# Two graph-attention layers on one core: tiles of layer 0 turned by TensorE, layer 1 in chunks of one head

## The chip, the core and the metric

One NeuronCore of a Trainium2 chip runs the whole program in one launch. TensorE (PE in profiles) multiplies, VectorE (DVE) and ScalarE (ACT) do element work, GpSimd (POOL) does element work and starts transfers, SyncE (SP) starts transfers only. The metric is the device time of one execution in microseconds (us). Times of the kernel before: 5212.3 us in the median of three runs, 5207.23 to 5238.38.

## The reference

`x` is 8192 x 128, `adj` is an 8192 x 8192 matrix of int32 zeros and ones. Both layers normalise the rows of x, apply relu, attend over the same `adj`, and add the result to x. Layer 0 has 2 heads of 64 values, layer 1 has 8 heads of 16. Cut to what matters:

```python
# layer 0; layer 1 is the same with 8 heads, one weight matrix and an elu at the end
h = jnp.maximum(_layernorm(x), 0.0)
s1, s2 = (h @ W1.T + b1) . a1,  (h @ W2.T + b2) . a2      # per node and head
e = leaky_relu(s1[:, None, :] + s2[None, :, :], 0.2)
att = softmax(where(adj == 1, e, -9e15), axis=1)
x = x + einsum('ijh,jhc->ihc', att, h @ W3.T + b3)
```

The exponential of a leaky relu of a sum splits into two products: where s1[i] + s2[j] is positive the weight is a function of i times a function of j, and where it is negative it is another such product. So each kernel makes two 0/1 masks over (j, i), one of the edges with a positive sum ("plus") and one of the others ("minus"), and multiplies them with value vectors that are already scaled by their function of j. A value vector is held as three bf16 parts whose sum is the f32 value (PARTS = 3), together with a column of ones that gives the denominator.

## The kernel before, in words

The program has five stages, each closed by a barrier of all engines (`phase_over`): a prologue for layer 0 (layer norm, projections, value parts in the table `Xt`), the main part of layer 0, a prologue for layer 1, the main part of layer 1, and a closing elementwise pass (`fin_`).

**Layer 0** goes through 16 chunks of 512 rows i. A chunk needs `adj` turned to (j, i). GpSimd loads pieces of 512 x 1024 of `adj` as bf16 (L799) into two slots, SyncE turns each with four transposing transfers (L764) into `adjT`, GpSimd shrinks the turned piece to fp8 by another transfer (L806), and SyncE stores it to DRAM for layer 1 (L768). A group is two blocks of 128 columns j for both heads: ScalarE computes the sign mask as a very steep sigmoid (L652), VectorE multiplies it with the turned adjacency (L711) and subtracts it from it for the minus mask (L714), and TensorE takes each 128 x 128 mask tile as weights and streams 195 columns of values (L747). A sweep of 32 groups fills eight PSUM banks. ScalarE and VectorE copy them out (L669), and GpSimd combines and divides (L827 to L842).

**Layer 1** reads the stored fp8 adjacency. It goes through 8 chunks of 1024 rows, four times, two heads at a time. A group is four blocks of j. ScalarE makes the sign mask of one head and a part of the other's (L933), VectorE the rest by a comparison (L973), VectorE ands both with the adjacency as int32 words (L983), and TensorE multiplies the two masks and the adjacency itself with 102 columns each (L1017): the minus sums come from the difference. Four mask slots (`SLOTS`) of two heads and four adjacency slots of two groups decouple the engines. At the end of a chunk ScalarE copies eight banks out (L945), and GpSimd combines, divides and stores (L1081 to L1100) while the next chunk runs.

Every engine runs its instructions in the order written; semaphores are the only ties between engines. No planner decides anything.

Of the kernel before, what the change touches and what calls it, by code (L numbers as in the profile page):

```python
# [35 lines left out]
GJ0 = 2  # L36
GJ1 = 4
SLOTS = 4
S0 = 2
AHEAD0 = 1  # L40
AHEAD = 2
SHARED = (3, 5, 7, 9, 11, 13)
WIDE = 2
# [4 lines left out]
def gat_kernel(nc, x, adj, W1, b1, W2, b2, W3, W3T, b3, a, Ww, WwT, Wb, aw, ab, ident_in, out):  # L48
# [7 lines left out]
    NG0 = NB // GJ0  # L56
    NG1 = NB // GJ1
# [3 lines left out]
    with ctx:  # L61
# [20 lines left out]
        ident = sb("ident", [P, P], f32)  # L82
        ones = sb("ones", [P, P], f32)
        minus1 = sb("minus1", [P, NB], f32)
        minus_half = sb("minus_half", [P, NB], f32)
        thr = sb("thr", [P, NB, H1], f32)
# [9 lines left out]
        WORK = 22656  # L96
# [52 lines left out]
        nat = [r.take(bf16, IB, JP * P) for _ in range(S0)]  # L149
        adjT = [r.take(bf16, JP, CH) for _ in range(S0)]  # L150
        mplus = [[r.take(bf16, GJ0, CH) for _ in range(H0)] for _ in range(SLOTS)]
        mminus = [[r.take(bf16, GJ0, CH) for _ in range(H0)] for _ in range(SLOTS)]
        small = [r.take(fp8, JP, CH) for _ in range(2)]
        s1bc0 = r.take(f32, H0, CH)
        stage0 = r.take(f32, IB, H0, 2 * PARTS * K0)

        r = Region(0, WORK, work)
        adj8 = [r.take(fp8, WIDE, JP, CH) for _ in range(SLOTS)]
        mask8 = [r.take(fp8, 2, WIDE, GJ1, CH) for _ in range(SLOTS)]
        s1bcA = [r.take(f32, CW) for _ in range(2)]  # L160
        s1bcD = r.take(f32, CW)
        stage1 = r.take(f32, IW, 3 * 2 * PARTS * K1)
        ep = r.take(f32, IW, 2, K1)
        ep2 = r.take(f32, IW, 2, K1)

        w0 = sb("w0", [P, H0, PARTS * K0], f32)
# [4 lines left out]
        flag1 = r.take(f32, IW, 2)  # L171
        rec1 = r.take(f32, IW, 2)
        agg_sb = r.take(f32, IW, 2, HD1)
# [4 lines left out]
        r = Region(0, SLOTS * 2 * WIDE * JP * CH // 4, work)  # L178
# [5 lines left out]
        bank = [ctx.enter_context(nc.psum_tensor(f"bank{i}", [P, 512], f32)) for i in range(8)]  # L184
# [30 lines left out]
        consts = sem("consts")  # L215
        weights_in_psum = sem("weights_in_psum")
# [168 lines left out]
        def pro_dve(p):  # L385
# [57 lines left out]
            for q in range(4):  # L443
# [13 lines left out]
                nc.vector.tensor_scalar(thr[:, bl, 0:H], s2v, -1.0, None, ALU.mult)  # L457
# [9 lines left out]
        def pro_act(p):  # L467
# [21 lines left out]
            for g in range(LG + 4):  # L489
                if g < LG:  # L490
                    squares(g)
                if g == 2 and p.l == 0:
                    for l in range(2):
                        weights_act(l)
                if g == 3:
# [85 lines left out]
        def norm_last():  # L581
# [44 lines left out]
        nat_in = [sem(f"nat_in{s}") for s in range(S0)]  # L626
        transposed = [sem(f"transposed{s}") for s in range(S0)]
        shrunk = [sem(f"shrunk{s}") for s in range(S0)]
        mask_stored = [sem(f"mask_stored{s}") for s in range(2)]
        s1bc_in = [sem(f"s1bc_in{h}") for h in range(H0)]  # L630
        side_ready0 = [sem(f"side_ready0_{h}") for h in range(H0)]
# [4 lines left out]
        bank_free0 = [sem("bank_free0_act"), sem("bank_free0_dve")]  # L636
        stage_free0 = sem("stage_free0")
        x_chunk_in = sem("x_chunk_in")
        x1_ready = sem("x1_ready")
        x1_stored = sem("x1_stored")  # L640
        pool_step0 = sem("pool_step0")
        X0 = Xt[:, 0:NB * H0 * 2 * PARTS * K0].rearrange("p (b h t k) -> p b h t k", h=H0, t=2, k=PARTS * K0)

# [4 lines left out]
        def side0(c, k, h):  # L648

            act.wait_ge(masks_free0, at(c, NG0, k + 1))  # L650
            for j in range(GJ0):
                last = nc.scalar.activation(mplus[k % SLOTS][h][:, j, :], s1bc0[:, h, :], ACT.Sigmoid, scale=STEEP,  # L652
                                            bias=steep_s2[:, k * GJ0 + j, h:h + 1])
            last.then_inc(side_ready0[h], 1)

        def s1_load0(c, h):
            act.dma_start(s1bc0[:, h, :], s1row0[c, h].unsqueeze(0).to_broadcast([P, CH])).then_inc(s1bc_in[h], 16)

        def copy_out0(c, who):

            eng, copy = (act, nc.scalar.copy) if who == 0 else (dve, nc.vector.tensor_copy)
            eng.wait_ge(stage_free0, at(c, IB, IB))
            for n in range(4):
                i, h = 2 * who + n // 2, n % 2
                if 4 * who + n < 7:
                    eng.wait_ge(sums_ready0, at(c, 7, 4 * who + n + 1))
                else:
                    eng.wait_ge(masks_free0, at(c, NG0, NG0 + SLOTS))
# [587 lines left out]
```

## Time and profile before

| | |
|---|---|
| median of the runs | 5212.3 us |
| span of the profiled execution, first to last instruction | 5220.0 us |
| main part of layer 0 (164 to 2310 us) | 2146 us |
| prologue of layer 1 (2310 to 2470 us) | 160 us |
| main part of layer 1 (2470 to 5158 us) | 2688 us |
| closing pass (5158 to 5220 us) | 62 us |
| busy share of the span: PE, DVE, ACT, POOL | 78%, 83%, 75%, 30% |

For the profiled execution the profile gives the span and no separate total, so its own time is taken as this span of 5220.0 us; it lies within the runs' spread. A row of operations shows output and inputs, tile shape and count, then the time in which any of them ran and the mean duration of one; instructions of one engine overlap a little, so the mean times the count is more than the busy time. `work` is the one large SBUF buffer from which most tiles are cut.

### The profile page before, as it was taken

What the parts mean: (1) busy time and instruction counts of PE and PEld (TensorE: products, weight loads), DVE (VectorE), ACT (ScalarE), POOL (GpSimd) and SP (SyncE); (2) the same over time, 40 slices, a digit from 0 to 9 for tenths busy, and PEclk for the clock granted to TensorE, in tenths of its full rate; (3) what the DMA queues carried; (4) which work ended last, traced back from release to release, by engine and by line L of the source; (5) the groups of instructions that cost most, each with busy time, mean ns of one, the idle gap of its engine ahead of it and who ended that gap; (6) DMA issues with size and microseconds to landing.
All of it is one profiled execution on the core that took longest, in us unless ns stands there. A gap on an engine that the chain in (4) does not pass through costs nothing.

```text
span 5220.0 us, 159565 instructions
## 1 busy us (share of the span) xinstructions
PE 4093.7 (78%) x66018; PEld 3949.2 (76%) x66018; DVE 4349.2 (83%) x5383; ACT 3911.2 (75%) x4917; POOL 1542.5 (30%) x1663
## 2 busy tenths in 40 slices
PE   4577776777677777763989898988989898988894
PEld 2577776777667677752989898988889898888884
DVE  7566666676666666688999999999999999999997
ACT  4566666566566566655998898999998898988894
POOL 6133333333333333346121313132221313131221
PEclk7788889898899898886999999999999999999897
DMA  1999999999999999991333333333333333333336
GB/s 36 160 198 198 200 197 187 191 206 197 190 198 195 192 198 200 189 186 60 112 119 115 117 116 117 120 114 124 110 121 113 117 116 117 120 114 122 104 120 164
DMA packets 794190, 766.28 MB, mean 147 GB/s; under 512 B 555742, under 2 KB 614368, under 8 KB 793504
## 3 DMA queue, kind: packets, MB, share of 16 engines
q1 hardware_dynamic: 692696, 516.52, 41.9%
q0 software_dynamic: 90032, 213.67, 23.9%
q10 hardware_dynamic: 10786, 25.63, 1.5%
q8 instruction: 601, 9.85, 0.8%
q14 instruction: 75, 0.61, 0.0%
HBM read 604.38 MB, written 84.21 MB: 132 GB/s over the span
## 4 chain that ended last, share of the span: by engine, by line
DVE 29%; DMA 26%; SPq 13%; issue 11%; PE 10%; ACT 6%; POOL 4%; POOLq 1%; DVEq 1%; ACTq 0%
DMA work<-work 20%; DVE work L973 18%; SPq L764 12%; PE bank L1017 8%; DVE work L983 8%; ACT work L933 6%; DMA work<-s_rows 2%; DMA adjT<-work 2%; DMA x_dram<-x_in 1%; POOL work L381 1%; DVE work L436 1%; PE bank L573 1%; DVE Xt L440 1%; PE bank L747 0%; DMA work<-agg_dram 0%
## 5 line engine op out<-in xcount | busy, mean ns | idle before, releaser
L1017 PE MATMUL bank<-Xt,work 128*128 128x102 bf16 x49152 | 2393.6, 212 | 336.4 <-DVE work L983 265.6
L1017 PEld LDWEIGHTS bank<-Xt,work 128*128 128x128 fp8e4 x49152 | 2358.4, 99 | 371.7 <-issue 363.9
L933 ACT ACTIVATE work<-work,steep_s 128x1024 fp8e4<-128x1024 f32 x2240 | 2345.5, 1145 | 158.0 <-PE bank L1017 151.6
L747 PE MATMUL bank<-Xt,work 128*128 128x195 bf16 x16384 | 1597.3, 262 | 596.9 <-DVE work L714 592.7
L747 PEld LDWEIGHTS bank<-Xt,work 128*128 128x128 bf16 x16384 | 1520.9, 104 | 673.3 <-issue 644.9
L652 ACT ACTIVATE work<-work,steep_s 128x512 bf16<-128x512 f32 x2048 | 1310.1, 712 | 784.2 <-PE bank L747 707.6
L973 DVE TENSOR_SCALAR work<-work,thr 128x1024 fp8e4<-128x1024 f32 x1856 | 1436.3, 833 | 82.8 <-DMA work<-s_rows 80.0
L711 DVE TENSOR_TENSOR work<-work 128x1024 bf16<-128x1024 bf16 x1024 | 755.0, 777 | 692.2 <-DMA work<-work 679.4
L983 DVE TENSOR_TENSOR work<-work 128x1024 int32<-128x1024 int32 x1024 | 1239.8, 1251 | 8.4 <-ACT work L933 7.1
L714 DVE TENSOR_TENSOR work<-work 128x1024 bf16<-128x1024 bf16 x1024 | 752.8, 775 | 0.0
L1081 POOL TENSOR_TENSOR work<-work 128x816 f32<-128x816 f32 x32 | 87.8, 2744 | 1980.2 <-ACT work L945 1980.2
L799 POOL DMA_DIRECT2D work<-in_adj x126 | 98.5, 782 | 1217.2 <-DMA work<-work 1058.9
L945 ACT COPY work<-bank 128x306 f32<-128x306 f32 x256 | 84.4, 451 | 106.9 <-PE bank L1017 106.9
L381 POOL TENSOR_TENSOR work<-work 128x256 f32<-128x256 f32 x128 | 109.4, 873 | 64.2 <-ACT work L509 43.1
L1098 POOL TENSOR_TENSOR x_in<-work,minus 128x16 f32<-128x16 f32 x32 | 117.4, 3670 | 5.7 <-POOL work L1097 5.7
L806 POOL DMA_DIRECT2D work<-work x128 | 69.4, 542 | 96.6 <-DMA adjT<-work 66.1
L573 PE MATMUL bank<-wcat,work 128*128 128x132 f32 (+1 forms) x256 | 44.8, 352 | 66.5 <-DVE work L446 66.4
L573 PEld LDWEIGHTS bank<-wcat,work 128*128 128x128 f32 x256 | 43.3, 255 | 67.7 <-DVE work L446 67.7
L1083 POOL TENSOR_TENSOR work<-work 128x544 f32<-128x544 f32 x64 | 89.5, 1399 | 11.4 <-POOL work L1083 5.7
L1087 POOL TENSOR_TENSOR work<-work,Ci 128x136 f32<-128x136 f32 x64 | 79.0, 1253 | 7.7 <-POOL work L1087 7.7
L829 POOL TENSOR_TENSOR w<-work 128x390 f32<-128x390 f32 x60 | 73.9, 1232 | 11.0 <-POOL work L828 11.0
L436 DVE TENSOR_TENSOR work<-work,Xt 128x520 f32<-128x520 f32 (+1 forms) x64 | 59.3, 929 | 15.6 <-ACT Xt L519 15.0
(106 smaller groups left out, 1384.3 us busy)
## 6 DMA issues: line engine op xcount, KB each, us to landing
work<-adjT SPq DMA_DIRECT2D x256, 1024.0 KB, 5.8
work<-in_adj POOLq DMA_DIRECT2D x128, 1024.0 KB, 10.2
work<-work POOLq DMA_DIRECT2D x128, 512.0 KB, 11.9
adjT<-work SPq DMA_DIRECT2D x128, 512.0 KB, 6.1
work<-s_rows SPq DMA_DIRECT2D x32, 512.0 KB, 3.9
work<-s_rows ACTq DMA_DIRECT2D x32, 512.0 KB, 6.4
work<-work SPq DMA_TRANSPOSE x512, 6.6
work<-s_rows ACTq DMA_DIRECT2D x32, 256.0 KB, 7.1
```

The lines of the kernel that those rows point to most:

```text
L381: pool.tensor_tensor(o[:, :, :, t, 0:HD], Vv.rearrange("p b (h d) -> p b h d", h=H), bc(bexp[:, bl, 0:H, t], HD), ALU.mult)
L573: last = nc.tensor.matmul(bank[t % 4][:, b * p.VW:(b + 1) * p.VW], hT[:, (2 * t + b) * P:(2 * t + b + 1) * P], wcat[p.l][:, 0:p.VW], start ...
L652: last = nc.scalar.activation(mplus[k % SLOTS][h][:, j, :], s1bc0[:, h, :], ACT.Sigmoid, scale=STEEP, bias=steep_s2[:, k * GJ0 + j, h:h + 1])
L711: nc.vector.tensor_tensor(m, m, m0, ALU.mult).then_inc(plus_ready0, 1)
L714: nc.vector.tensor_tensor(mminus[k % SLOTS][h], m0, mplus[k % SLOTS][h], ALU.subtract).then_inc(minus_ready0, 1)
L747: last = nc.tensor.matmul(bank[n][:, t * PARTS * K0:(t + 1) * PARTS * K0], m[k % SLOTS][h][:, j, i * P:(i + 1) * P], X0[:, b, h, t, :], st ...
L764: sync.dma_start_transpose(adjT[s][:, :, i * P:(i + 1) * P], nat[s][:, i, :]).then_inc(transposed[s], 16)
L933: last = nc.scalar.activation(mask8[k % SLOTS][:, h, :, j, :], s1, ACT.Sigmoid, scale=STEEP, bias=steep_s2[:, k * GJ1 + j, w.h + h:w.h + h ...
L973: last = nc.vector.tensor_scalar(mask8[k % SLOTS][:, 1, :, j, :], s1bcD.rearrange("p (a n) -> p a n", a=WIDE), thr[:, k * GJ1 + j, w.h + 1 ...
L983: nc.vector.tensor_tensor(m, m, m0, ALU.bitwise_and).then_inc(mask_ready, 1)
L1017: last = nc.tensor.matmul(bank[i][:, n * M1:(n + 1) * M1], mask, X1[:, b, o:o + M1], start=b == 0 and n == 0, stop=b == NB - 1 and n == 2, ...
L1098: chain(pool.tensor_tensor(rec1, ep[:, :, :, HD1], minus1[:, 0:IW * 2].rearrange("p (i h) -> p i h", h=2), ALU.pow))
```

## The change

Layer 0: pieces of `adj` are loaded as fp8 into three slots. TensorE turns them: a 128 x 128 tile is the weight, a bf16 identity (`ident16`) is streamed, and the turned tile lands in PSUM; eight such products are a pair of blocks, which ScalarE copies as fp8 into `ring`, a buffer of 96 blocks. The turning of a later chunk is spread over the sweeps: one pair in each group from the third sweep on, two in the first two sweeps. The transposing transfers and the shrinking transfers are gone; SyncE stores from the ring. A sweep now covers one head, a group four blocks of j: ScalarE makes two sign masks, VectorE two, and VectorE makes the plus and the minus mask with an and and a xor on int32 words. VectorE folds the three parts when it empties a bank, so GpSimd combines shorter rows.

Layer 1: a chunk is one head by 2048 rows, of which there are 32, each of 16 groups of four blocks. ScalarE makes two or three of the four sign masks of a group by a table (`ACT_BLOCKS`), VectorE the others with a comparison of two operations, and one and for the group. The products with the adjacency alone are made for all eight heads at once, for two of the sixteen row tiles in each chunk, 408 columns wide. A chunk uses five of the eight banks in rotation. VectorE folds the banks, combines after each chunk and divides after every eighth; GpSimd has no work in this stage. An adjacency slot holds one group, of which there are three.

```diff
-GJ0 = 2
+GJ0 = 4
-WIDE = 2
+ADJ_SLOTS = 3
+NAT_SLOTS = 3
+RING = 96
+ACT_BLOCKS0 = 2
+T_LAG = 3
+ACT_BLOCKS = (2, 3, 2, 3, 2, 2, 3, 2, 2, 3, 2, 3, 2, 2, 3, 2)
+WIDE = 4
...
+            for j in range(ACT_BLOCKS0, GJ0):
+                last = nc.vector.tensor_scalar(plus0[G % SLOTS][:, j, :], s1bc0[sweep % 2], -STEEP,
+                                               steep_s2[:, g * GJ0 + j, h:h + 1], ALU.mult, ALU.is_le, saturate=False)
+            last.then_inc(side_dve0, 1)
...
+            nc.vector.tensor_tensor(plus, plus, m0, ALU.bitwise_and).then_inc(plus_ready0, 1)
+            dve.wait_ge(plus_ready0, G + 1)
+            nc.vector.tensor_tensor(minus, plus, m0, ALU.bitwise_xor).then_inc(minus_ready0, 1)
...
+            def turn(u):
+                if u >= 1:
+                    pe.wait_ge(t_copied, u)
+                piece = u // PIECE_PAIRS
+                pe.wait_ge(nat_in[piece % NAT_SLOTS], 16 * (piece // NAT_SLOTS + 1))
...
+            nc.scalar.copy(ring[:, slot:slot + 2, :].rearrange("p j n -> p (j n)"), psum[:, 6 * 512:8 * 512],
+                           saturate=False).then_inc(t_copied, 1)
...
+            def load(piece):
+                pool.wait_ge(t_in_psum, (piece - NAT_SLOTS + 1) * PIECE_PAIRS)
+                nat_load(piece)
...
+            for c in range(NCH):
                 for q in range(NP):
+                    if c + 1 < NCH:
+                        load((c + 1) * NP + q)
+                    if c >= 1 and q < IB:
+                        norm(c - 1, q)
...
+                    if G >= ADJ_SLOTS:
+                        sync.wait_ge(group_done, G - ADJ_SLOTS + 1)
+                        adj_load(G)
...
+                for j in range(ACT_BLOCKS[g], GJ1):
+                    last = nc.vector.tensor_scalar(mask8[G % SLOTS][:, :, j, :], s1, -STEEP, steep_s2[:, g * GJ1 + j, h:h + 1],
+                                                   ALU.mult, ALU.is_le, saturate=False)
+                last.then_inc(side_dve, 1)
+                dve.wait_ge(adj_in[G % ADJ_SLOTS], 16 * (G // ADJ_SLOTS + 1))
+                dve.wait_ge(side_act, G + 1)
+                dve.wait_ge(side_dve, G + 1)
...
+                nc.vector.tensor_tensor(m, m, m0, ALU.bitwise_and).then_inc(mask_ready, 1)
...
+            sync.wait_ge(agg_ready, NW)
+            sync.dma_start(aggchunk[NW - 1], agg_view).then_inc(agg_stored, 16)
```

VectorE in layer 1 before, two groups (L973 the comparison, L983 the and):

```order
L973 TENSOR_SCALAR work<-work,thr 128x2x512 x4
L983 TENSOR_TENSOR work<-work 128x1024 x2
L973 TENSOR_SCALAR work<-work,thr 128x2x512 x3
L983 TENSOR_TENSOR work<-work 128x1024 x2
```

VectorE in layer 1 of the changed kernel, the second to fifth group of a chunk (L997 the comparison, L1005 the and, L1009 a fold out of PSUM, L1041 and L1042 the first part of the combination):

```order
L997 TENSOR_SCALAR work<-work,steep_s 128x4x512
L1005 TENSOR_TENSOR work<-work 128x2048
L1009 TENSOR_REDUCE work<-psum 128x170 x2
L997 TENSOR_SCALAR work<-work,steep_s 128x4x512 x2
L1005 TENSOR_TENSOR work<-work 128x2048
L1009 TENSOR_REDUCE work<-psum 128x170
L1009 TENSOR_REDUCE work<-psum 128x34
L1009 TENSOR_REDUCE work<-psum 128x136
L997 TENSOR_SCALAR work<-work,steep_s 128x4x512
L1005 TENSOR_TENSOR work<-work 128x2048
L1009 TENSOR_REDUCE work<-psum 128x136
```

Instructions are twice as wide, one and takes the place of two, and the folds of the chunk before stand between the groups of the next.

GpSimd in layer 0 of the changed kernel, from the last loads of one chunk to the second load of the next (L830 a load, L853 the load of x, L859 to L872 the combination of one row tile); before, a load (L799) and a shrinking transfer (L806) alternated, and a combination stood behind every second load:

```order
L830 DMA work<-in_adj 128x4x1024 x5
L853 DMA x_in<-in_x 128x4x128
L859 TENSOR_TENSOR work<-work,Ai 128x2x65
L860 TENSOR_TENSOR work<-work,Ci 128x2x65
L861 TENSOR_TENSOR w<-work 128x2x65
L864 TENSOR_SCALAR flag<-w 128x2
L865 TENSOR_TENSOR w<-sumV,flag 128x2x65
L867 TENSOR_TENSOR w<-w 128x2x65
L868 TENSOR_TENSOR rec<-w,minus 128x2
L869 TENSOR_TENSOR w<-w,rec 128x2x64
L872 TENSOR_TENSOR x_in<-x_in,w 128x128
L830 DMA work<-in_adj 128x4x1024
```

The second load of a chunk's pieces now stands behind the first combination, which waits for the sweep before to end.

## Rows read from the trace of the kernel before

**Rows 1.** Windows by stage: length, busy time per engine, granted clock, DMA share, GB/s.
```profile
164.00:2310.00 2146.00, 1596.95 (x16383) 1520.84 (x16384) 1464.18 (x2109) 1332.49 (x2111) 693.04 (x945) 0.90 1.13 195
2310.00:2470.00 160.00, 50.16 (x232) 32.98 (x229) 136.19 (x193) 73.37 (x149) 103.50 (x112) 0.66 0.31 89
2470.00:5158.00 2688.00, 2393.58 (x49152) 2358.39 (x49152) 2596.75 (x2879) 2423.06 (x2493) 629.11 (x465) 0.96 0.36 115
5158.00:5220.00 62.00, 0.00 (x0) 0.00 (x0) 34.53 (x32) 11.33 (x15) 15.23 (x15) 0.54 1.06 273
```

**Rows 2.** Waits, 164 to 2310 us: who waited for whom, total us, times, longest.
```profile
DVE work L711 <- DMA work<-work: 679.4, 126, 21.2
PE bank L747 <- DVE work L714: 592.7, 182, 57.7
```

**Rows 3.** DMA issues, 300 to 2200 us: count, KB each, median us to landing.
```profile
work<-in_adj POOLq DMA_DIRECT2D x113, 1024.0 KB, 10.2
work<-work SPq DMA_TRANSPOSE x452, 6.6
```

**Rows 4.** Timeline of layer 0, 1200 to 1216 us: start, length, engine, operation, count.
```profile
1206.14 2.56 ACT L652 ACTIVATE work<-work,steep_s 128x512 bf16<-128x512 f32 x4 [0.20 <-PE bank L747]
1206.89 1.28 DVE L711 TENSOR_TENSOR work<-work 128x1024 bf16<-128x1024 bf16 x2
...
1207.12 9.11 PE L747 MATMUL bank<-Xt,work 128*128 128x195 bf16 x104 [1.02 <-DVE work L714]
```

**Rows 5.** Costliest groups, copies out of PSUM: count, busy us, mean ns, idle before.
```profile
L945 ACT COPY work<-bank 128x306 f32<-128x306 f32 x256 | 84.4, 451 | 106.9 <-PE bank L1017 106.9
...
L669 DVE COPY work<-bank 128x390 f32<-128x390 f32 x64 | 31.5, 555 | 3.7 <-PE bank L747 3.7
```

**Rows 6.** Timeline of GpSimd, one combination in layer 0, its first and last instruction.
```profile
1191.06 0.84 POOL L827 TENSOR_TENSOR work<-work,Ai 128x390 f32<-128x390 f32 x1
...
1200.18 0.68 POOL L842 TENSOR_TENSOR x_in<-x_in,w 128x128 f32<-128x128 f32 x1 [0.18 <-POOL w L839]
```

**Rows 7.** Windows of layer 1, GpSimd busy in the first, idle in the second.
```profile
3978.00:4003.00 25.00, 15.49 (x263) 14.79 (x261) 25.00 (x24) 21.11 (x26) 19.65 (x15) 0.85 0.34 112
4010.00:4060.00 50.00, 50.00 (x1093) 50.00 (x1090) 47.64 (x57) 49.85 (x49) 0.00 (x0) 1.00 0.39 122
```

**Rows 8.** The same two windows, the comparisons of L973 alone: VectorE busy, count.
```profile
3978.00:4003.00 25.00, 14.98 (x16) 0.85 0.34 112
4010.00:4060.00 50.00, 24.68 (x36) 1.00 0.39 122
```

**Rows 9.** Timeline of layer 1, 5130 to 5154 us.
```profile
5129.20 14.66 ACT L933 ACTIVATE work<-work,steep_s 128x1024 fp8e4<-128x1024 f32 x14
...
5133.97 2.74 DVE L973 TENSOR_SCALAR work<-work,thr 128x1024 fp8e4<-128x1024 f32 x4
5136.62 2.36 DVE L983 TENSOR_TENSOR work<-work 128x1024 int32<-128x1024 int32 x2
5138.89 2.07 DVE L973 TENSOR_SCALAR work<-work,thr 128x1024 fp8e4<-128x1024 f32 x3
...
5139.12 8.98 PE L1017 MATMUL bank<-Xt,work 128*128 128x102 bf16 x192 [0.20 <-DVE work L983]
```

**Rows 10.** Line L402, one operation, 8 elements: ns minimum/median/maximum, first and last start.
```profile
L402 DVE TENSOR_SCALAR work<-work x16: 170/172/915, 6.7 to 2352.3; 128x8 f32<-128x8 f32 x16
```

**Rows 11.** Line L407, two operations in one instruction, 8 elements.
```profile
L407 DVE TENSOR_SCALAR work<-work x16: 171/892/1167, 11.2 to 2356.9; 128x8 f32<-128x8 f32 x16
```

**Rows 12.** DMA issues, 2600 to 5100 us.
```profile
work<-adjT SPq DMA_DIRECT2D x238, 1024.0 KB, 5.8
```

**Rows 13.** Timeline of VectorE behind layer 0.
```profile
2313.73 1.78 DVE L592 TENSOR_TENSOR work<-work,Ci 128x1560 f32<-128x1560 f32 x1
2315.54 1.79 DVE L597 TENSOR_TENSOR work<-work 128x1560 f32<-128x1560 f32 x1
```

**Rows 14.** Timeline of the closing pass, its first instruction on VectorE.
```profile
5165.71 1.23 DVE L1148 SCALAR_TENSOR_TENSOR work<-work 128x1024 f32<-128x1024 f32 x1 [12.63 <-DMA work<-agg_dram]
```

More of the change, by code:

```diff
@@ L148, in gat_kernel @@
         r = Region(0, WORK, work)
[L149 to L155, printed above, removed]
-        r = Region(0, WORK, work)
[L158 to L166, printed above, removed]
+        nat = [r.take(fp8, IB, JP * P) for _ in range(NAT_SLOTS)]
+        ring = r.take(fp8, RING, CH)
+        plus0 = [r.take(fp8, GJ0, CH) for _ in range(SLOTS)]
+        minus0 = [r.take(fp8, GJ0, CH) for _ in range(SLOTS)]
+        s1bc0 = [r.take(f32, CH) for _ in range(2)]
+        stage0 = r.take(f32, IB, H0, 2 * K0)
+        flag_last = r.take(f32, IB, H0)
+        r = Region(0, WORK, work)
+        adj8 = [r.take(fp8, WIDE, GJ1, CH) for _ in range(ADJ_SLOTS)]
+        mask8 = [r.take(fp8, WIDE, GJ1, CH) for _ in range(SLOTS)]
+        s1bc = [r.take(f32, CW) for _ in range(2)]
+        sums1 = r.take(f32, IW, 2, K1)
+        acc1 = r.take(f32, IW, H1, K1)
+        low1 = r.take(f32, IW, H1, K1)
+        w0 = sb("w0", [P, H0, 2 * K0], f32)
         flag0 = sb("flag0", [P, H0], f32)
@@ L182, in gat_kernel @@
         fin_e = [r.take(f32, FB, D) for _ in range(FS)]
-        bank = [ctx.enter_context(nc.psum_tensor(f"bank{i}", [P, 512], f32)) for i in range(8)]
+        psum = ctx.enter_context(nc.psum_tensor("psum", [P, 8 * 512], f32))
+        bank = [psum[:, i * 512:(i + 1) * 512] for i in range(8)]
         def bc(ap, n):
@@ L656, in s1_load0 @@
[L656 to L666, printed above, removed]
-                else:
-                    eng.wait_ge(masks_free0, at(c, NG0, NG0 + SLOTS))
-                copy(stage0[:, i, h, :], bank[4 * who + n][:, 0:2 * PARTS * K0]).then_inc(bank_free0[who], 1)
@@ new lines, in gat_kernel, with side0 @@
+        FIRST_TURNED = range(4)
+        def side0(G):
+            sweep, g = G // NG0, G % NG0
+            if g == 0:
+                act.wait_ge(s1bc_in[sweep % 2], 16 * (sweep // 2 + 1))
+            if G >= SLOTS:
+                act.wait_ge(masks_free0, G - SLOTS + 1)
+            for j in range(ACT_BLOCKS0):
+                last = nc.scalar.activation(plus0[G % SLOTS][:, j, :], s1bc0[sweep % 2], ACT.Sigmoid, scale=STEEP,
+                                            bias=steep_s2[:, g * GJ0 + j, sweep % H0:sweep % H0 + 1], saturate=False)
+            last.then_inc(side_act0, 1)
@@ L801, in shrink @@
-            def shrink(c, q, first):
-                s = q % S0
-                wait_alone(pool, transposed[s], at(c, 64 * NP // S0, 64 * (q // S0 + 1)))
-                if not (first and q < 2):
-                    wait_alone(pool, mask_stored[q % 2], at(c, 16 * NP // 2, 16 * (q // 2)))
-                pool.dma_start(small[q % 2], adjT[s]).then_inc(shrunk[s], 16)
+            def load(piece):
+                pool.wait_ge(t_in_psum, (piece - NAT_SLOTS + 1) * PIECE_PAIRS)
+                nat_load(piece)
```

683 lines of the change are left out of this document (337 added, 346 removed).

## The prediction

> **What bounds the kernel now.** I read the windows by stage first [rows 1], since the two layers have different limits. In layer 0 (2146 us) no engine is busy for more than 1597 us, but the DMA share is 1.13: the 16 DMA engines are full. The waits say the same: VectorE's mask products wait 679.4 us for the transposing transfers, and TensorE waits 592.7 us for VectorE behind them [rows 2]. When TensorE has work it runs 104 products of 195 columns in 9.11 us, 87.6 ns each [rows 4]; all 16384 at that pace are 1435 us. So layer 0 is bound by the path of load, turn and shrink, not by arithmetic.
>
> In layer 1 (2688 us) VectorE is busy for 2596.75 us [rows 1]. Its price list is in the timeline [rows 9]: a comparison of 1024 elements 0.67 us (2.74 for four less 2.07 for three), an and of 1024 words 1.18. A group needs 3.625 comparisons on average and two ands, 2.43 + 2.36 = 4.79 us, and 512 groups are 2450 us. The other 240 us come from GpSimd: while it combines, 25 us hold only 263 matmuls; while it rests, 50 us hold 1093 at a clock of 1.00 [rows 7]. The comparisons alone show why: 16 take 14.98 us with GpSimd busy, 0.94 each, and 36 take 24.68 without it, 0.69 each [rows 8].
>
> **Layer 0, part by part.** Removed: four transposing transfers and one shrinking transfer per piece, 128 pieces. What stays for DMA is the load, one store and small rows, so the full resource goes. Next in line is TensorE. The 16384 products of 195 columns stay; added are 8 per pair, 512 pairs, so 4096 products of 128 columns. The trace has 102 columns at 46.8 ns (8.98 us for 192 [rows 9]) and 195 at 87.6; the slope is 0.439 ns per column, so 128 cost 58.2 ns. Bounds are those two rows; the nearer is 102. Per group 32 x 0.0876 + 8 x 0.0582 = 3.27 us, and 512 groups are **1674 us**.
>
> This price is an observed rate, weight loads included. The Trainium skill, "TensorE: Matmul & The Clock Gate", section "Back-to-back issue gap", puts a stream of weight load and matmul at about 81 ns for 128 columns. By that the turning would be 332 us instead of 238, and the sum 94 us longer. The trace speaks against it, with 46.8 ns for 102 columns here, so I stay with the slope.
>
> Cover in layer 0: ScalarE has two sigmoids of 512 at 0.62 ((2.56 - 0.71)/3, with the 0.71 of a single one being 2.56 less three steps) [rows 4] and one copy of 1024 out of PSUM. 306 elements take 84.4/256 = 0.33 us [rows 5]; with 0.83 ns per further element (from 512 at 0.62 to 1024 at 14.66/14 = 1.05 [rows 9]) that is 0.93. Together 2.17 us per group. VectorE has two comparisons of 512 (0.67 less half its streaming, 0.38), an and and a xor of 512 words (bounded above by 0.64, the same bytes as bf16 in rows 4), two own waits of 0.1, and a fold of 390 every four groups (31.5/64 = 0.49 [rows 5]): 2.4 us. Both are under 3.27. TensorE turns a pair only when ScalarE has copied the pair before, which it does within the group, as 2.17 < 3.27. If ScalarE is late, TensorE waits in the middle of a group.
>
> Added on TensorE's path: a load's arrival. In steady state a slot comes round every three pieces, 12 groups or 39 us, against 10.2 us to land [rows 3]. At a chunk's start it is tight. GpSimd's second load stands behind the first combination, which waits for the sweep's first fold, some 2 us before the new chunk. A combination took 9.8 us from L827 to L842 [rows 6]; two instructions fewer and shorter rows leave 7 to 9. So the load is issued at 6 us, lands at 17, and is wanted after 4.5 groups, 14.7 us. I take 3.4 us for each of 15 chunks, **50 us**; the bounds are 0 and 10 us each. Start and drain are 20 us. Layer 0 comes to 1674 + 50 + 20 = **1744 us**, 402 less.
>
> **Between and behind.** The last chunk's normalisation on VectorE has three operations of 1560 elements at 1.8 us [rows 13], which become a third as wide, and loses two sums: 5 us, bounds 0 and 7. The prologue of layer 1 becomes 155 us. Behind layer 1, SyncE now waits for the last stored result before it starts the closing loads. VectorE folds, combines and divides alone there, about 3 + 1.3 + 12 us by the prices below, and the store follows, so **+20 us**: 82. Before, the first closing instruction came 7.7 us after the end of the products [rows 14], because loads ran beside GpSimd's last combination.
>
> **Layer 1, part by part.** GpSimd goes, so VectorE's undisturbed prices hold throughout. Per chunk (16 groups):
> - 26 comparisons of 2048. Two of 1024 are 1.34, the upper bound. An almost empty one lasts 0.17 [rows 10], one of 1024 lasts 2.07 - 2 x 0.67 = 0.73, so 0.55 ns per element; 0.67 + 0.56 = 1.23. Taken 1.25, sum 32.5 us.
> - 16 ands of 2048 words. Twice 1.18 is the upper bound 2.36. The second of a pair adds little fixed cost; taken 2.2, sum 35.2.
> - 16 own waits. The and now needs VectorE's own comparisons, where before the first and took ScalarE's half. A waiting instruction starts 0.03 us behind the end of the other [rows 13] instead of overlapping by 0.07: taken 0.15, sum 2.4.
> - Folds of 510 three times, 408 twice, 102 once. At 0.49 for 390 [rows 5] and 1.05 ns per further element they are 3.1 us.
> - The combination, three operations of 272, is 1.3; the division, five operations of some 2176 elements at 2.3 and two small ones, is 12 us each eighth chunk, 1.5.
>
> That is 76.0 us a chunk, 4.75 a group, and 32 chunks are **2432 us**. With start and the bank wait at each chunk's first group I take **2455**, 233 less.
>
> The others beside it, per chunk: ScalarE 38 sigmoids of 2048 at 1.05 + 0.85 = 1.90, 72.2 us; TensorE 64 x 46.8 + 8 x 181 ns (408 columns, by the slope) = 4.44 per group, 71.1 us. Adjacency: a slot is loaded when its group is multiplied and is wanted three groups later. The loop is 4.44 (product) + 5.8 to land [rows 12] + 2.2 (and) + 0.5 for three wakeups = 12.9 us, or 4.3 per group. All four lie within 10%, so little cover is left.
>
> **Sum.** 164 + 1744 + 155 + 2455 + 82 = **4600 us**, 620 less than the profiled 5220.0 us, which is 8 us above the median of the runs (0.15%); I leave that out.
>
> **Rivals.**
> 1. *Layer 0 does not reach TensorE's pace*, because ScalarE's copy, VectorE's chain of comparison, and, xor and the wait for turned tiles form a ring. Against: sums of 2.17 and 2.4 us. For: GpSimd's combinations take 40% more per comparison [rows 8], and one PSUM pair is the only buffer. At 3.7 us a group layer 0 is 1964 us, and the time 4820.
> 2. *Layer 1 runs at the ring of adjacency slots.* Twice the bytes per group are loaded, and the ring has three slots of one group where it had four of two. The share of 0.36 in layer 1 [rows 1] becomes about 0.75. If a load lands in 8.5 us, the loop is 15.6/3 = 5.2 a group: layer 1 is 2680, the time 4825. It binds from 7.2 us.
> 3. *Slower:* the comparison of two operations (a product, then is_le against a column) loses the double rate that one of one operation has. At the 1.05 ns per element of the folds it costs 2.25 us for 2048, 1.00 more, 832 times: layer 1 is 3287, the time **5432**. It decides from 1.25 + 620/832 = 2.0 us. For: two operations on 8 elements have a median of 892 ns where one has 172 [rows 10, 11]. Against: the minimum is 171, the rest being waits behind GpSimd. The table of the Trainium skill's "VectorE: DVE Perf Modes" (section "The perf-mode tier table") gives this instruction the double rate for f32 in SBUF whatever its operations; no run here shows it for a wide one of two.
> 4. *Turning costs 81 ns a tile:* 4694 us, by TensorE's path in layer 0. The row for 102 columns is against it. The rule of the Trainium skill above is the same case.
>
> **Chances.** Forecast 0.58, with an own range of 4470 to 4720 (comparisons 1.17 to 1.34, loads 0 to 10 us a chunk, ands to 2.36); rival 1 0.13; rival 2 0.13; rivals 1 and 2 together 0.04 (5045); rival 3 0.06, and 0.02 for a price of the comparison near its point of decision, 2.0 us, which ends level; rival 4 0.04. The range 4450 to 4850 leaves out the tail of the first, the joint case and the third. About 1% is what a measurement of this kernel can tell from no change: faster 0.92, same 0.02, slower 0.06.
>
> **What would show it.** In the changed profile: layer 0 near 1744 us with TensorE above 90% busy, clock near 1.0 and DMA share below 0.8; its turning products near 58 ns; comparisons of 2048 near 1.25 us with no long ones; VectorE above 95% busy in layer 1 with 4.75 us a group; the closing pass 20 us later. Wrong: comparisons near 2.2 us; VectorE waiting for `adj` tiles in layer 1; TensorE waiting for ScalarE's copies in layer 0.

## The result and the profile after

The changed kernel takes 4554.64 us (median of 4 runs, 4549.27 to 4558.87), the kernel before 5218.45 us beside it (5207.23 to 5238.38). The ratio is 0.8712 with a 95% interval of 0.8686 to 0.8739: 13% faster. The prediction was 4600 us in a range of 4450 to 4850. The profiled execution of the changed kernel spans 4556.6 us.

The windows by stage of the changed kernel answer to [rows 1]: length, busy time of TensorE, its weight loads, VectorE, ScalarE and GpSimd, granted clock, DMA share, GB/s.

```profile
164.00:1807.00 1643.00, 1632.58 (x20465) 1624.74 (x20464) 1254.53 (x2176) 1195.27 (x1536) 458.03 (x696) 1.00 0.64 92
1807.00:1958.00 151.00, 49.88 (x228) 32.92 (x228) 127.95 (x181) 71.89 (x145) 103.53 (x112) 0.67 0.32 88
1958.00:4477.00 2519.00, 2302.82 (x36864) 1872.82 (x36864) 2334.61 (x1652) 2327.10 (x1218) 0.00 (x0) 0.98 0.75 228
4477.00:4557.00 80.00, 0.00 (x0) 0.00 (x0) 48.28 (x42) 8.46 (x8) 0.00 (x0) 0.51 0.86 223
```

Layer 0 lost 503 us (2146 to 1643), the prologue between 9, layer 1 169 (2688 to 2519); the closing pass gained 18. In layer 0 TensorE is now busy for 1632.58 of 1643 us at a granted clock of 1.00, its higher level, and the DMA share fell from 1.13 to 0.64. In layer 1 no engine stands out: TensorE, VectorE and ScalarE are all busy for 91 to 93%, and even the busiest, VectorE, is idle for 184 us. That is the part to explain.

Layer 0 on TensorE, from the timeline: start, length, line, count.

```profile
904.65 0.61 PE L763 MATMUL psum<-ident,work 128*128 128x128 bf16 x8
905.09 2.89 PE L783 MATMUL psum<-Xt,work 128*128 128x195 bf16 x32
907.82 0.61 PE L763 MATMUL psum<-ident,work 128*128 128x128 bf16 x8
```

Read the starts, since matmuls overlap: eight turning products take 0.44 us (55 ns each), 32 products of 195 columns 2.73 us (85 ns), a group 3.17 us. 512 groups of that are 1623 of the 1643 us. There is no wait between these rows. The waits of layer 0 name TensorE only for trifles:

```profile
PE psum L783 <- DVE work L729: 5.4, 1, 5.4
...
PE psum L763 <- ACT work L694: 2.2, 2, 1.1
```

Layer 1, all comparisons (L997) and ands (L1005) of VectorE: count, busy us, mean ns, idle time before them and its releasers.

```profile
L1005 DVE TENSOR_TENSOR work<-work 128x2048 int32<-128x2048 int32 x512 | 1173.8, 2292 | 181.6 <-DMA work<-adjT 130.8 <-ACT work L974 5.0 <-DVE work L997 1.5
L997 DVE TENSOR_SCALAR work<-work,steep_s 128x2048 fp8e4<-128x2048 f32 x832 | 1037.9, 1280 | 4.9 <-DMA work<-s_rows 4.9
```

The comparison lasts 1280 ns; the and lasts 2292 and waits 130.8 us in all for adjacency loads. The waits of the other engines in layer 1 show the rest (L1009 is the fold out of PSUM):

```profile
PE psum L1114 <- DVE work L1005: 183.0, 214, 48.5
ACT work L974 <- PE psum L1114: 174.5, 172, 5.0
DVE work L1005 <- DMA work<-adjT: 130.8, 177, 2.4
...
PE psum L1114 <- DVE work L1009: 71.0, 31, 3.6
```

Each waits for the next one round: VectorE for a load, TensorE for VectorE, ScalarE for TensorE. The longest of TensorE's waits, 48.5 us, stands before its first product of the layer. Summed by group from VectorE's timeline, 72 of the 130.8 us stand at groups 0 to 4 of a chunk, 25 at group 9 and 21 at group 12. The timeline at the start of a chunk shows one of the first kind.

```profile
3054.40 2.48 DVE L997 TENSOR_SCALAR work<-work,steep_s 128x2048 fp8e4<-128x2048 f32 x2
3057.10 2.29 DVE L1005 TENSOR_TENSOR work<-work 128x2048 int32<-128x2048 int32 x1 [0.22 <-DMA work<-adjT]
...
3059.45 2.88 PE L1114 MATMUL psum<-Xt,work 128*128 128x102 bf16 x60
3059.79 0.45 SPq L943 DMA_DIRECT2D work<-s_rows  x1
3062.82 2.29 DVE L1005 TENSOR_TENSOR work<-work 128x2048 int32<-128x2048 int32 x1 [2.23 <-DMA work<-adjT]
3065.03 1.28 DVE L1009 TENSOR_REDUCE work<-psum 128x170 f32<-128x510 f32 x2
...
3065.77 16.37 PE L1114 MATMUL psum<-Xt,work 128*128 128x102 bf16 x228 [3.45 <-DVE work L1009]
```

The and of group 1 waits 2.23 us for its load. Behind it in VectorE's program stands the fold that frees the PSUM banks which TensorE needs in group 0, so TensorE stops for 3.45 us after 60 products, and its delay delays the next release of an adjacency slot. The stop costs more than its length. TensorE's granted clock was 1.00 before it and is 0.50, its lower level, from 3067 to 3069 us:

```profile
3050.00:3059.00 9.00, 9.00 (x148) 7.44 (x146) 8.64 (x6) 8.90 (x6) 0.00 (x0) 1.00 0.77 201
3067.00:3069.00 2.00, 2.00 (x12) 1.05 (x11) 1.86 (x3) 0.12 (x1) 0.00 (x0) 0.50 0.01 4
```

31 chunks begin with such a stop. In 17 of them the granted clock of the 5 us behind it is 0.66 to 0.72, in the other 14 it is 1.00. The chain of waits of the changed kernel names the loads too: they carry 15% of the span.

```profile
PE psum L783 29%; PE psum L1114 17%; DMA work<-adjT 15%; DVE work L1005 11%; DVE work L997 7%; PE psum L763 5%; DVE work L1009 1%; ACT work L694 1%; ACT work L681 1%; POOL work L381 1%; DVE work L436 1%; DVE Xt L440 1%; POOLq L203 1%; PE psum L573 1%; ACT work L974 1%
```

### The profile page after: what moved, and what is told of

The parts are those of the page before. It is cut to its first block, busy times and chain, and to the rows that moved or that the text cites. A ratio compares the mean times of both kernels' runs of the same rounds, so it can differ in the third digit from the quotient of the medians.

```text
span 4556.6 us, 127922 instructions
## 1 busy us (share of the span) xinstructions
PE 4036.9 (89%) x57826; PEld 3565.7 (78%) x57826; DVE 3882.0 (85%) x4217; ACT 3673.4 (81%) x3062; POOL 664.8 (15%) x935
## 4 chain that ended last, share of the span: by engine, by line
PE 52%; DVE 25%; DMA 15%; ACT 3%; issue 2%; POOL 1%; SPq 1%; POOLq 1%; DVEq 0%; ACTq 0%
PE psum L783 29%; PE psum L1114 17%; DMA work<-adjT 15%; DVE work L1005 11%; DVE work L997 7%; PE psum L763 5%; DVE work L1009 1%; ACT work L694 1%; ACT work L681 1%; POOL work L381 1%; DVE work L436 1%; DVE Xt L440 1%; POOLq L203 1%; PE psum L573 1%; ACT work L974 1%
## 5 line engine op out<-in xcount | busy, mean ns | idle before, releaser
L1114 PE MATMUL psum<-Xt,work 128*128 128x102 bf16 (+1 forms) x36864 | 2302.8, 224 | 255.1 <-DVE work L1005 183.0
L974 ACT ACTIVATE work<-work,steep_s 128x2048 fp8e4<-128x2048 f32 x1216 | 2324.5, 1991 | 176.9 <-PE psum L1114 174.5
L1114 PEld LDWEIGHTS psum<-Xt,work 128*128 128x128 fp8e4 x36864 | 1872.8, 98 | 685.1 <-DVE work L1005 255.0
L783 PE MATMUL psum<-Xt,work 128*128 128x195 bf16 x16384 | 1481.0, 247 | 5.7 <-DVE work L729 5.4
L783 PEld LDWEIGHTS psum<-Xt,work 128*128 128x128 fp8e4 x16384 | 1388.8, 97 | 6.4 <-DVE work L727 5.6
L1005 DVE TENSOR_TENSOR work<-work 128x2048 int32<-128x2048 int32 x512 | 1173.8, 2292 | 181.6 <-DMA work<-adjT 130.8
L997 DVE TENSOR_SCALAR work<-work,steep_s 128x2048 fp8e4<-128x2048 f32 x832 | 1037.9, 1280 | 4.9 <-DMA work<-s_rows 4.9
L681 ACT ACTIVATE work<-work,steep_s 128x512 fp8e4<-128x512 f32 x1024 | 683.0, 714 | 200.2 <-PE psum L783 200.1
L694 ACT CAST work<-psum 128x1024 fp8e4<-128x1024 f32 x512 | 517.9, 1011 | 255.3 <-PE psum L763 255.2
L716 DVE TENSOR_SCALAR work<-work,steep_s 128x512 fp8e4<-128x512 f32 x1024 | 478.5, 509 | 111.0 <-PE psum L783 90.0
L727 DVE TENSOR_TENSOR work<-work 128x512 int32<-128x512 int32 x512 | 357.4, 698 | 215.6 <-ACT work L681 167.1
L729 DVE TENSOR_TENSOR work<-work 128x512 int32<-128x512 int32 x512 | 365.4, 714 | 17.5
L830 POOL DMA_DIRECT2D work<-in_adj x128 | 99.8, 780 | 744.6 <-PE psum L763 692.9
L1009 DVE TENSOR_REDUCE work<-psum 128x170 f32<-128x510 f32 (+1 forms) x192 | 102.5, 575 | 2.0 <-PE psum L1114 2.0
L859 POOL TENSOR_TENSOR work<-work,Ai 128x130 f32<-128x130 f32 x60 | 37.1, 618 | 349.8 <-DVE work L742 348.5
```

The costliest lines, as they stand in the source:

```text
L681: last = nc.scalar.activation(plus0[G % SLOTS][:, j, :], s1bc0[sweep % 2], ACT.Sigmoid, scale=STEEP, bias=steep_s2[:, g * GJ0 + j, sweep % ...
L694: nc.scalar.copy(ring[:, slot:slot + 2, :].rearrange("p j n -> p (j n)"), psum[:, 6 * 512:8 * 512], saturate=False).then_inc(t_copied, 1)
L716: last = nc.vector.tensor_scalar(plus0[G % SLOTS][:, j, :], s1bc0[sweep % 2], -STEEP, steep_s2[:, g * GJ0 + j, h:h + 1], ALU.mult, ALU.is_ ...
L727: nc.vector.tensor_tensor(plus, plus, m0, ALU.bitwise_and).then_inc(plus_ready0, 1)
L729: nc.vector.tensor_tensor(minus, plus, m0, ALU.bitwise_xor).then_inc(minus_ready0, 1)
L783: last = nc.tensor.matmul(bank[n % 6][:, t * U0:(t + 1) * U0], m[G % SLOTS][:, j, i * P:(i + 1) * P], X0[:, b, h, t, :], start=b == 0 and ...
```

## Experiments

All are timed against the kernel before on the same chip. Where a difference to the changed kernel is given, it is to its 4554.6 us; the medians of the kernel before lay between 5218 and 5227 us in these runs, so a difference of less than some 10 us is not read.

**1. Is layer 0 TensorE's sum?** Every turning product twice:

```
-                    for i in range(IB):
+                    for i in (0, 1, 2, 3, 0, 1, 2, 3):
```

> The changed kernel with every turning product of layer 0 issued twice (4096 products of 128 columns more, the second writes the same values). Theory (layer 0 is TensorE's sum, 99% busy): 4096 x 55 to 56 ns = 225 to 230 us more, layer 0 near 1870, the whole 4780. Rival (TensorE is only seemingly full, a ring of copies and masks sets the pace): less than 120 us more.

Measured: 4770.06 us (4764.79 to 4777.62), 215 more; layer 0 is 1858 us:

```profile
164.00:2022.00 1858.00, 1849.28 (x24470) 1847.88 (x24468) 1262.31 (x2172) 1199.23 (x1537) 425.19 (x696) 1.00 0.57 82
```

The timeline of TensorE in it:

```profile
1100.77 1.05 PE L763 MATMUL psum<-ident,work 128*128 128x128 bf16 x16
1101.66 2.89 PE L783 MATMUL psum<-Xt,work 128*128 128x195 bf16 x32
```

Sixteen take 0.89 us, 56 ns each; the added work comes through almost whole (215 of 4096 x 55 ns = 225). The theory holds: added work on TensorE comes out as time, so layer 0 is TensorE's.

**2. What bound layer 0 before?** The turning transfers replaced by copies of as many bytes, first in 256-byte pieces, then in whole 2 KB rows:

```
-  sync.dma_start_transpose(adjT[s][:, :, i * P:(i + 1) * P], nat[s][:, i, :])
+  sync.dma_start(adjT[s][:, :, i * P:(i + 1) * P], nat[s][:, i, :].rearrange("p (j n) -> p j n", n=P))
   or
+  sync.dma_start(adjT[s].rearrange("p j n -> p (j n)")[:, i * JP * P:(i + 1) * JP * P], nat[s][:, i, :])
```

> The kernel before the change with layer 0's turning transfers replaced by plain copies of the same bytes between the same buffers (adjacency is not turned, so the values are not the reference's; everything else stays). Theory (the turning transfers fill the DMA engines, whose share in layer 0 is 1.13): without them layer 0 goes to what VectorE needs, 1597 us busy, that is 1620 to 1750 us instead of 2146, the whole to 4690 to 4830. Rival (the path of load, transfer and shrinking is bound by bytes and latency, not by the turning): the whole stays above 5050.

> The kernel before the change with layer 0's turning transfers replaced by copies of the same bytes in whole 2 KB rows (adjacency is not turned, so the values are not the reference's). In the run with plain copies in 256-byte pieces the DMA share of layer 0 stayed at 1.04 and layer 0 lost only some 160 us. Theory (the DMA engines are filled by the number of small pieces, and layer 0 follows them): with 2 KB pieces the share falls below 0.85 and layer 0 goes to 1600 to 1800 us, the whole to 4660 to 4860. Rival (the path of load, transfer, shrinking and storing is bound by the latency of its steps and the buffers between them): the share falls, but layer 0 stays above 1900, the whole above 4960.

Measured: 5064.75 us (5063.63 to 5067.18) and 4849.29 us (4838.58 to 4884.58), where before beside them took 5227.09 and 5225.82. Layer 0 up to its last product, first of the small pieces, then of the whole rows (the profiled run of these took 4884.58 us, 35 more than the median):

```profile
164.00:2156.00 1992.00, 1564.52 (x16384) 1497.41 (x16384) 1465.41 (x2109) 1331.29 (x2110) 692.84 (x945) 0.91 1.03 210
```

```profile
164.00:1965.00 1801.00, 1498.35 (x16384) 1462.42 (x16384) 1406.36 (x2110) 1329.96 (x2109) 921.75 (x945) 0.92 0.96 232
```

The wait of VectorE's mask products in the second, where [rows 2] has 679.4 us:

```profile
DVE work L711 <- DMA work<-work: 365.3, 49, 23.4
```

The first theory is refuted: layer 0 did not go to 1620 to 1750 us, and the whole stayed above 5050, as the rival said. The second came out on time (4849 in 4660 to 4860, layer 0 at the edge of its range), but not by its reason: even copies in whole rows leave the DMA share at 0.96, not below 0.85. The turning as such cost only 154 us (2146 to 1992), small pieces another 191. What fills the DMA engines is the whole path of load, turn, shrink and store. Layer 0 gets shorter as the share comes down (1.13, 1.03, 0.96), and with the path gone, in the changed kernel, the share is 0.64. Whether the full engines set layer 0's time before, or the path's latency with its two slots, these runs do not tell apart.

**3. What did GpSimd cost layer 1 before?** Its arithmetic left out (waits, signals and the store stay; the diff removes the eleven steps of `main1_pool`):

> The kernel before the change without GpSimd's arithmetic in layer 1 (the combination and division of each chunk are left out, its waits, signals and the store of the result tile stay; the aggregated values are not the reference's). Theory (GpSimd's combinations slow VectorE's comparisons from 0.69 to 0.94 us and stop them at a chunk's end, 240 us in all): layer 1 falls from 2688 to 2440 to 2480 us, the whole to 4980 to 5020. Rival (the chunk's end is slow because the banks are copied out there, whatever GpSimd does): the whole stays above 5130.

Measured: 5064.39 us (5057.86 to 5078.88) against 5227.09. Layer 1:

```profile
2471.00:5006.00 2535.00, 2359.01 (x49152) 2329.18 (x49152) 2405.80 (x2880) 2416.45 (x2495) 34.54 (x31) 0.97 0.38 122
```

Layer 1 fell by 153 us, not by 240. VectorE's busy time did fall, by 191 us (2596.75 to 2405.80), but waits stayed that GpSimd has no part in. The comparisons wait for the broadcast of the next rows, first in the kernel before, then without GpSimd's arithmetic:

```profile
DVE work L973 <- DMA work<-s_rows: 75.2, 31, 3.0
```

```profile
DVE work L973 <- DMA work<-s_rows: 64.2, 26, 4.5
```

The theory had a right cause and gave it too much.

**4. The same cause, put back into the changed kernel:** 20 GpSimd operations per chunk on a tile of nobody else's.

```
+            for n in range(CHUNKS):
+                pool.wait_ge(group_done, n * GROUPS + 8)
+                for k in range(20):
+                    pool.tensor_tensor(spare, spare, spare, ALU.subtract).then_inc(pool_step0, 1)
...
```

> The changed kernel with arithmetic added on GpSimd in layer 1: in each of the 32 chunks, from group 8 on, 20 differences of 256 f32 elements on a tile that nobody else uses, some 0.9 us each. Theory (GpSimd's use of SBUF slows VectorE's comparisons, and this is what the change removed): comparisons beside it go from 1.28 to over 1.6 us, and the whole gets 60 to 150 us longer. Rival (GpSimd cost the kernel before only at the end of a chunk, where its results were waited for): comparisons stay at 1.28 us and the whole within 15 us of 4555.

Measured: 4657.91 us (4656.18 to 4660.28), 103 more. One stretch with GpSimd busy, by line (count, busy us, mean ns):

```profile
L1127 POOL TENSOR_TENSOR x_in<-x_in 128x256 f32<-128x256 f32 x20 | 36.1, 1804 | 43.9 <-PE psum L1114 42.4
...
L997 DVE TENSOR_SCALAR work<-work,steep_s 128x2048 fp8e4<-128x2048 f32 x13 | 20.9, 1634 | 0.0
L1005 DVE TENSOR_TENSOR work<-work 128x2048 int32<-128x2048 int32 x7 | 17.3, 2472 | 1.0 <-DMA work<-adjT 0.2
```

Comparisons go from 1280 to 1634 ns, ands from 2292 to 2472, though nothing waits for GpSimd's results; from 3101 to 3140 us, with GpSimd at rest, they are back at 1280 and 2292. Over layer 1 VectorE is busy for 188 us more than in the changed kernel, and it is now the engine that is nearly always busy (96%):

```profile
1958.00:4577.00 2619.00, 2287.60 (x36864) 1858.01 (x36864) 2522.38 (x1652) 2335.61 (x1218) 1157.34 (x640) 0.99 0.71 220
```

The theory holds. GpSimd's operations seem to suffer as well: 1804 ns here, where its line (ns minimum/median/maximum over all) has 612 at the shortest:

```profile
L1127 POOL TENSOR_TENSOR x_in<-x_in x640: 612/1475/2737, 2006.4 to 4571.7; 128x256 f32<-128x256 f32 x160
```
The Trainium skill's "SBUF — State Buffer" (section "SBUF: two separate sides") describes one port pair that GpSimd and some VectorE instructions, those in a 2-port mode or with two SBUF inputs, lock for a whole instruction; the slowing here agrees. That a loser blocks fully for each instruction can't be read from the means: 354 ns per comparison is less than one GpSimd operation.

**5. What holds layer 1 now?** A fourth adjacency slot. With all eight heads' accumulated rows it does not fit (the work area would take 101504 bytes of a partition, and 97596 are left). To make room those of one head alone are kept, and the division reads them for all heads:

```
-ADJ_SLOTS = 3
+ADJ_SLOTS = 4
...
-        acc1 = r.take(f32, IW, H1, K1)
+        acc1 = r.take(f32, IW, 1, K1)
```

> The changed kernel with four adjacency slots in layer 1 instead of three. To make room, the accumulated rows of only one head are kept, and the division reads that one for all heads: the number and shape of all operations stay, the aggregated values of layer 1 are not the reference's. Theory (the ring of three slots sets much of layer 1: the chain of waits goes through adjacency loads for 15% of the span): VectorE's waits for adjacency loads, 131 us, fall below 40, layer 1 goes from 2519 to 2400 to 2450 us, the whole kernel to 4435 to 4490. Rival (the three engines, each 91 to 93% busy, cannot run closer together): the whole stays within 20 us of 4555.

And a version that needs no room: TensorE reads one quarter of a slot only (the low tiles), so the other three are loaded anew as soon as the and has read them.

```
-                        sync.wait_ge(group_done, G - ADJ_SLOTS + 1)
-                        adj_load(G)
+                        sync.wait_ge(mask_ready, G - ADJ_SLOTS + 1)
+                        adj_load(G, adj_parts(G)[:-1])
+                        sync.wait_ge(group_done, G - ADJ_SLOTS + 1)
+                        adj_load(G, adj_parts(G)[-1:])
```

> The changed kernel with three slots, but three quarters of each slot are loaded anew as soon as VectorE's and has read them, and only the quarter that TensorE multiplies for its low tiles waits for the product as before (two or three transfers of 256 to 768 KB per group instead of one of 1024). Theory (the ring through TensorE's product is what binds: product 4.5 + landing 6.4 + and 2.2 + wakeups): the loop loses about 4.5 us for most of its bytes, and layer 1 falls like with a fourth slot, the whole to 4435 to 4500. Rival (a transfer's landing itself is the limit, or three transfers land later than one): within 20 us of 4555, or slower.

Measured: 4456.38 us (4456.03 to 4457.30) and 4458.20 us (4456.14 to 4460.10), 98 and 96 less than the changed kernel, as the theory said. Layer 1 with early loads, then its ands with the idle time before them, its chain of waits by line, and a wait of TensorE (L1012 is the comparison, L1020 the and, L1024 the fold, in this kernel's lines):

```profile
1958.00:4379.00 2421.00, 2264.03 (x36864) 1861.62 (x36864) 2334.95 (x1652) 2314.99 (x1218) 0.00 (x0) 0.99 0.74 238
```

```profile
L1020 DVE TENSOR_TENSOR work<-work 128x2048 int32<-128x2048 int32 x512 | 1173.8, 2293 | 79.6 <-ACT work L989 8.2 <-DVE work L1012 2.4 <-DMA work<-adjT 2.1
```

```profile
ACT work L989 30%; PE psum L783 29%; DVE work L1020 7%; DVE work L1012 6%; PE psum L1129 5%; PE psum L763 5%; DVE work L1024 1%; ACT work L694 1%; ACT work L681 1%; POOL work L381 1%; DVE work L436 1%; PE psum L573 1%; DVE Xt L440 1%; POOLq L203 1%; DMA work<-agg_dram 0%
```

```profile
PE psum L1129 <- DVE work L1024: 39.9, 30, 1.7
```

VectorE's wait for loads went from 130.8 to 2.1 us, and the loads have left the chain; ScalarE's sigmoids (L989 here) are its longest part instead. TensorE's busy time for the same products fell too, by 39 us: its waits for folds are 1.7 us at the longest, and the granted clock behind each of the 30 is 1.00. The DMA share hardly moved (0.75 and 0.74): not the bytes bound, but the time at which a slot came free.

**6. The folds and the burst at a chunk's start.** The folds one group earlier, and, apart from that, the 1 MB broadcast of the next row at group 9:

```
-                if g == 1:
+                if g == 0:
                     copy_out(n, 0)
...
-                    if g == 2 and n + 1 < CHUNKS:
+                    if g == 9 and n + 1 < CHUNKS:
```

> The changed kernel with the folds, the combination and the division of layer 1 put one group earlier in VectorE's program (the first two folds behind the masks of group 0 instead of group 1). Theory (the folds stand behind an and that waits for a load, and TensorE needs them in the middle of group 0): TensorE's 71 us of waiting for folds goes, layer 1 falls by 40 to 70 us, the whole to 4485 to 4515. Rival (the chunk's start is set by the arrival of the adjacency loads, whatever TensorE waits for first): TensorE waits for the masks instead, the whole stays within 15 us of 4555.

> The changed kernel with the 1 MB broadcast of the next chunk's row issued at group 9 of a chunk instead of group 2. Theory (this burst shares the DMA engines with three adjacency loads and makes them land late, just where the folds fall): VectorE's waits for adjacency loads move from groups 1 to 4 to groups 9 to 12, and layer 1 falls by 20 to 50 us since the two delays no longer fall together. Rival (the burst has nothing to do with it): the waits stay at groups 1 to 4 and the time within 10 us of 4555.

Measured: 4524.09 us (4522.26 to 4526.47), 31 less, and 4579.69 us (4575.37 to 4588.67), 25 more. The waits of the early folds:

```profile
PE psum L1114 <- DVE work L1005: 241.8, 268, 48.7
...
DVE work L1005 <- DMA work<-adjT: 86.4, 137, 2.9
```

TensorE's 71 us for folds are gone as expected, but 59 of them came back as waits for masks (183.0 to 241.8). The rest of the gain is the clock: from 2010 to 4440 us it is 1.00, where the changed kernel has 0.98 up to 4470, and TensorE's busy time falls by 26 us (2302.8 to 2276.9). Together that is 38 us; layer 1 is 35 shorter (2484), and not 40 to 70: between theory and rival.

The late burst takes its wait along, as one chunk of that run shows: the first row is the broadcast on SyncE's queue, the next the third and behind it.

```profile
3023.97 1.28 SPq L943 DMA_DIRECT2D work<-s_rows  x1
...
3036.46 2.29 DVE L1005 TENSOR_TENSOR work<-work 128x2048 int32<-128x2048 int32 x1 [1.77 <-DMA work<-adjT]
```

So the burst does delay the loads behind it. Over all chunks the waits for loads at groups 9 and 10 rise from 25 to 65 us, and those at groups 0 to 4 fall from 72 to 48. But the gain that the theory drew from this is refuted: VectorE's waits for loads sum to 144.6 us where they were 130.8, so the two delays apart cost more than together.

**7. Together:** early loads, early folds, and the closing pass's first loads issued before the last result is waited for.

> The changed kernel with three things together: three quarters of an adjacency slot loaded anew right behind the and, the folds one group earlier, and the closing pass's first six tiles' loads issued before the last result is waited for. Theory (the parts add: 97 us for the early loads, 18 for the closing, 10 to 35 for the folds, less than the 30 alone since part of it was the ring): 4405 to 4435. Rival (with the ring gone ScalarE's 72 us of sigmoids per chunk set layer 1, and earlier folds change nothing): 4435 to 4450.

Measured: 4447.63 us (4445.05 to 4449.41; ratio to before 0.8511, 0.8500 to 0.8523), the fastest of all. Layer 1 and its closing pass, then its chain (L1018 is the and, L1010 the comparison):

```profile
1958.00:4380.50 2422.50, 2261.32 (x36864) 1856.38 (x36864) 2334.10 (x1650) 2316.52 (x1218) 0.00 (x0) 0.99 0.74 238
4380.50:4448.00 67.50, 0.00 (x0) 0.00 (x0) 48.41 (x43) 8.46 (x8) 0.00 (x0) 0.53 1.00 264
```

```profile
PE psum L783 30%; DVE work L1018 22%; DVE work L1010 21%; PE psum L763 5%; DVE work L1022 2%; ACT work L987 2%; PE psum L1127 1%; ACT work L694 1%; ACT work L681 1%; POOL work L381 1%; DVE work L436 1%; PE psum L573 1%; DVE Xt L440 1%; POOLq L203 1%; DVEq L1015 1%
```

The closing is 12 us shorter (67.5 for 80). Layer 1 is where early loads alone had it (2422 and 2421 us), so the folds give nothing once the ring is gone: the rival's time holds, but not that ScalarE sets it, since the chain now runs over VectorE's comparisons and ands. With 2334 and 2317 us of work the two are nearly level.

## Why the prediction was right, and where not

The total, 4600 for 4554.6, was right by 1%. The mechanism of layer 0 was the forecast's; in layer 1 one cover that it counted on did not hold. Its terms were off in both directions.

- **Layer 0: 1744 predicted, 1643 measured.** TensorE's path was the right bound (99% busy, experiment 1). Two terms were mis-sized. The group was priced at 3.27 us and takes 3.17: 85 ns for 87.6 and 55 for 58.2, 51 us over 512 groups. A part of that is the reading of [rows 4]: a row's length runs to the end of its last product (2.89 us above, where the starts give 2.73), so 9.11 us for 104 products read some 0.16 us long. And the 50 us for late loads at chunk starts were nothing: no wait of TensorE for a load is in the list. The forecast's own numbers gave less than its 3.4 us a chunk: issue at 6 and 10.2 to land are 16.2, 1.5 behind the 14.7. The combination before the second load was taken as 7 to 9 us; here it is 5.6, from the first operation to the issue of the load:

```profile
1006.43 0.40 POOL L859 TENSOR_TENSOR work<-work,Ai 128x130 f32<-128x130 f32 x1 [23.19 <-DVE work L742]
...
1012.00 0.84 POOL L830 DMA_DIRECT2D work<-in_adj  x1 [0.30 <-POOL x_in L872]
```

- **The price of a turn.** The slope between two rows [rows 4, 9] gave 58.2 ns, measured 55 to 56. The rule of the Trainium skill, "TensorE: Matmul & The Clock Gate" ("Back-to-back issue gap"), 81 ns, does not hold for this stream: rival 4 falls.
- **Rival 1** falls: ScalarE's copies cost TensorE 2.2 us in the whole layer.
- **Rival 3** falls: the comparison with two operations lasts 1280 ns, and a second one behind it adds 1.20 (two in 2.48 in the timeline), for the forecast's 1.25; two of 1024 took 1.34 before [rows 9]. It keeps the double rate, as the table in the Trainium skill's "VectorE: DVE Perf Modes" ("The perf-mode tier table") has it.
- **Layer 1: 2455 predicted, 2519 measured.** VectorE's prices were right: 2334.6 us busy are 73.0 per chunk, and the forecast's 76.0 less its 2.4 of own waits are 73.6. The step that failed is that the adjacency loop (4.3 us per group) stays hidden behind VectorE (4.75); the forecast's own sign against it, VectorE waiting for `adj` tiles, is there with 130.8 us. The loop's parts were each a little short: the landing 6.5 us for 5.8 (below), the and 2.29 for 2.2, the product 2302.8/512 = 4.50 for 4.44 (4.42 with early loads, so the excess came with the stops and the lower clock behind them). Together with the same 0.5 us for wakeups, an estimate, that is 13.8 us, 4.6 per group. VectorE's own pace without the ring is 4.7 (2421/512), so even the measured averages would still hide the loop: it binds in places, at the groups named above, and an average over all groups does not see that. Which delay comes first at each of these groups stays open. What the ring costs is shown by experiment 5: 96 to 98 us. Rival 2 named this ring, with a threshold of 7.2 us of landing; it costs time already at 6.5, and less than the rival's 225. Without it layer 1 is 2421 us, 34 below the forecast.

```profile
work<-adjT SPq DMA_DIRECT2D x512, 1024.0 KB, 6.5
...
work<-s_rows SPq DMA_DIRECT2D x32, 1024.0 KB, 7.9
```

- **"The other 240 us come from GpSimd"** was too much: 153 by experiment 3, and 64 us of VectorE's waits for broadcast rows stayed. It did no harm to the sum, which was made from undisturbed prices.
- **Prologue and closing:** 151 for 155, 80 for 82. The closing pass does wait for the last division, as said.

So an error of 101 us in layer 0 (too long) and one of 64 in layer 1 (too short) stood against each other. That is luck: the sum is nearer than its parts deserve.

## What to carry to other kernels

When several engines come out within 10% of each other, don't just add up the one that is longest: work out each ring of buffers with every step in it, and expect a ring that is nearly as long as the engine to cost time, even where the averages hide it. A buffer need not be held until its last reader is done if that reader wants a quarter of it; releasing the rest at once was worth as much as another slot. And before making a transfer cheaper, ask whether the whole path of transfers fills the engines: here two cheaper forms of the turn left them at 0.96 and more.

## What the runs showed of the hardware that was not expected

- A GpSimd operation on 128x256 elements slows VectorE without any data in common: comparisons 1280 to 1634 ns, integer ands 2292 to 2472 ns. Its own duration goes from 612 ns at the shortest to 2737, with a median of 1475.
- TensorE's stops at the chunk starts of layer 1 cost clock as well: the granted clock was 0.66 to 0.72 in the 5 us behind 17 of 31 of them, and 1.00 behind all of the shorter ones with early loads. The same 36864 products kept TensorE busy for 2302.8 us in the one and 2264.0 in the other.
- A stream of 128-column products with a weight load each runs at 55 to 56 ns per product at a granted clock of 1.00, whether eight or sixteen stand in a row.
- SBUF-to-SBUF copies of 256 KB land in 5.3 us in 256-byte pieces and in 3.6 us in 2 KB rows (the DMA issues of the two runs, below); the turning transfer of the same bytes took 6.6 [rows 3].

```profile
work<-work SPq DMA_DIRECT2D x512, 256.0 KB, 5.3
```

```profile
work<-work SPq DMA_DIRECT2D x512, 256.0 KB, 3.6
```
